# Opening in parts, the experts' bias as one fp32r product, the residual sum on GpSimd, and refitted orders in an encoder block

### What does this kernel compute?

```python
h = patches(x) @ tok_W.T + tok_b                    # 32 x 784 x 64
h = concatenate([h, txt], axis=1)                   # 32 x 816 x 64
n = layernorm(h)
Q, K, V = n @ Wq + bq, n @ Wk + bk, n @ Wv + bv
h = h + softmax(Q @ K.T / 8) @ V
n = layernorm(h)
logits = softmax(relu(n @ router_w1 + router_b1) @ router_w2 + router_b2)
top_w, top_i = top_k(logits, 2)
share = softmax(top_w)
expert_e = relu(relu(n @ w1[e] + b1[e]) @ w2[e] + b2[e]) @ w3[e] + b3[e]
h = h + sum over the two chosen e of share_e * expert_e
```

### What was edited?

- The opening is cut into parts, each with a semaphore of its own. The token weights are loaded behind the first band of image 0; query and first-layer weights, and the text of image 0, come next; the 21 loads of the experts' later weights move behind the load of image 1. ScalarE issues half of the pixel loads of images 0, 1 and 2. `prepare` becomes six functions on PE and eight on VectorE, and VectorE's first `total1` no longer stands behind all of them. ScalarE runs one small activation early (`warm`).
- The experts' bias becomes one fp32r product of 128 partitions x 408 columns. For this the 12 share rows of 408 tokens are read back from `share_rows` three times more, into rows 0, 32 and 64 of `raw_shares`; ScalarE rounds them to `shares` (`shares_high`), VectorE puts the rounding's rest into the third block (`shares_low`), and `b3` holds the bias in matching blocks.
- The residual sum of attention moves from VectorE to GpSimd.
- The orders of all engines' calls in every step, and the lists of PSUM banks, are refitted. In `steady`, PE's `expert_bias` moves from behind `hidden2(S, 4)` to ahead of `scores_t(S, 6)`; in `drain_5` to behind `hidden2(S, 5)`.

```diff
             def body(S):
+                if 0 < S.at < RING:
+                    load_text(S)
                 if Step(S.at + 1).runs("X"):
-                    load_image(Step(S.at + 1))
-                if S.runs("X"):
+                    load_image(Step(S.at + 1), range(BAND))
+                if S.at == 0:
+                    load_weights()
+                if S.at >= RING and S.runs("X"):
                     load_text(S)
...
+                    if S.has("T", 1):
+                        sp.wait_ge(shares_split, S.count("T", 1, back=1))
+                    for first in BIAS_ROWS:
+                        sp.dma_start(raw_shares[first:first + 2 * E_, :], share_rows[k].rearrange("h e t -> (h e) t")
+                                     ).then_inc(shares_loaded, 16)
...
+            def residual(S):
+                if S.runs("P"):
+                    for i in range(2):
+                        wait_read(pool, use(S, "attn", i))
+                    if S.has("P", RING):
+                        wait_read(pool, USES[S.at - 1, ("back",)])
+                    pool.tensor_tensor(h2[:, S.ring("P"), :], attn[:, :], h1[:, S.ring("P"), :],
+                                       ALU.add).then_inc(h2_ready, 1)
...
             def expert_bias(S):
                 if S.runs("F"):
-                    wait_read(pe, last_use(S, "weights"))
+                    pe.wait_ge(shares_split, S.count("F", 1))
                     bank = take(S, "moe")
-                    for t in range(TT):
-                        for rows in HALVES:
-                            pe.matmul(bank[rows, t * ROWS:(t + 1) * ROWS], b3[:, t, rows], exact_t[:, S.side("F"), :],
-                                      start=(t == 0), stop=False)
+                    pe.matmul(bank[:, 0:HALF], b3[:, :], shares[:, :], start=True, stop=False)
...
             def fill_1(S):
-                prepare(S)
+                prepare_query(S)
+                prepare_first(S)
+                prepare_expert(S)
                 patches_turned(S)
+                prepare_score(S)
+                embed(S)
                 norm1_turned(S, 0)
                 norm1_turned(S, 1)
-                embed(S)
                 query(S)
+                prepare_bias(S)
...
+            def load_half(S):
+
+                b = S.image("X") + 1
+                rows = x[b, 0].rearrange("(t r p) (c w) -> r c t p w", t=TT, p=PATCH, w=2 * PATCH)
+                for i in range(BAND):
+                    for t in range(TT // 2, TT):
+                        act.dma_start(pixels[i * n:(i + 1) * n, b, t, :].rearrange("c (p w) -> c p w", p=PATCH),
+                                      rows[i, :, t]).then_inc(pixels_loaded[b], 16)
...
+            def shares_high(S):
+                if S.runs("F"):
+                    act.wait_ge(shares_loaded, 48 * S.count("F", 1))
+                    if S.has("F", 1):
+                        act.wait_ge(chunks_done, S.count("F", CHUNKS, 1, back=1))
+                    act.activation(shares[0:96, :], raw_shares[0:96, :], ACT.Copy).then_inc(shares_rounded, 1)
...
             def fill_0(S):
+                load_half(S)
                 patches_copy(S)
+                load_first(S)
...
+            def shares_low(S):
+                if S.runs("F"):
+                    dve.wait_ge(shares_rounded, S.count("F", 1))
+                    low = slice(BIAS_ROWS[2], 96)
+                    dve.tensor_tensor(shares[low, :], raw_shares[low, :], shares[low, :].bitcast(F32), ALU.subtract
+                                      ).then_inc(shares_split, 1)
...
             def fill_1(S):
-                prepare(S)
+                prepare_turned(S)
                 total1(S)
+                prepare_eyes(S)
+                prepare_first(S)
                 variance1(S)
+                add_bias(S)
+                prepare_expert(S)
+                prepare_score(S)
                 low1(S, 0)
                 low1(S, 1)
-                add_bias(S)
+                prepare_spread(S)
+                prepare_router(S)
+                prepare_bias(S)
```

More of the change, by code:

```diff
@@ L58 @@
 STEADY_USES = (
[L59 to L83, removed]
+    ("A", ("scores", 0, 0), 0),
+    ("A", ("scores", 0, 1), 2),
+    ("A", ("scores", 1, 0), 7),
+    ("A", ("scores", 1, 1), 4),
+    ("B", ("scores_t", 0, 0), 5),
+    ("B", ("scores_t", 0, 1), 1),
+    ("P", ("attn", 0), 6),
@@ new lines @@
+    ("P", ("attn", 1), 3),
+    ("T", ("router",), 0),
+    ("X", ("patches",), 5),
+    ("A", ("scores", 2, 0), 2),
+    ("A", ("scores", 2, 1), 1),
+    ("B", ("scores_t", 1, 0), 7),
+    ("B", ("scores_t", 1, 1), 4),
+    ("A", ("keys", 0), 6),
+    ("A", ("keys", 1), 3),
+    ("A", ("scores", 3, 0), 2),
+    ("A", ("scores", 3, 1), 5),
+    ("B", ("scores_t", 2, 0), 7),
+    ("B", ("scores_t", 2, 1), 0),
+    ("T", ("logits",), 4),
+    ("F", ("hidden1", 2), 3),
+    ("F", ("hidden1", 3), 6),
@@ L98 @@
[L98 to L114, removed]
@@ L115 @@
-    ("P", ("norm2",), 3),
-    ("T", ("weights",), 6),
+    ("F", ("hidden2", 2), 4),
+    ("A", ("scores", 5, 0), 0),
+    ("A", ("scores", 5, 1), 2),
+    ("B", ("scores_t", 3, 0), 1),
+    ("B", ("scores_t", 3, 1), 3),
+    ("B", ("scores_t", 4, 0), 6),
+    ("B", ("scores_t", 4, 1), 5),
+    ("F", ("hidden1", 4), 7),
+    ("F", ("hidden1", 5), 4),
+    ("B", ("scores_t", 5, 0), 0),
+    ("B", ("scores_t", 5, 1), 1),
+    ("A", ("scores", 6, 0), 3),
+    ("A", ("scores", 6, 1), 2),
+    ("E", ("norm1", 0), 6),
@@ new lines @@
+    ("R", ("back",), 5),
+    ("E", ("norm1", 1), 7),
+    ("X", ("embed",), 4),
+    ("F", ("moe",), 3),
+    ("B", ("scores_t", 6, 0), 2),
+    ("B", ("scores_t", 6, 1), 0),
+    ("T", ("hidden1", 0), 5),
+    ("T", ("hidden1", 1), 1),
+    ("E", ("query", 0), 6),
+    ("E", ("query", 1), 7),
+    ("F", ("hidden2", 3), 2),
+    ("F", ("hidden2", 4), 0),
+    ("B", ("blend",), 6),
+    ("F", ("hidden2", 5), 2),
+    ("A", ("shift",), 0),
+    ("P", ("norm2",), 5),
+    ("T", ("weights",), 2),
@@ new lines @@
+        ("A", ("scores", 3, 1), 4),
+        ("A", ("scores", 4, 0), 2),
+        ("A", ("scores", 4, 1), 1),
+        ("A", ("scores", 5, 0), 3),
+        ("A", ("scores", 5, 1), 5),
+        ("X", ("patches",), 6),
+        ("A", ("scores", 6, 0), 1),
+        ("A", ("scores", 6, 1), 0),
+        ("X", ("embed",), 6),
+        ("E", ("norm1", 0), 5),
+        ("E", ("norm1", 1), 2),
+        ("A", ("shift",), 0),
+        ("E", ("query", 0), 4),
+        ("E", ("query", 1), 2),
+    ),
+    (
+        ("A", ("keys", 0), 1),
+        ("A", ("keys", 1), 0),
+        ("A", ("scores", 0, 0), 4),
+        ("A", ("scores", 0, 1), 6),
+        ("B", ("scores_t", 0, 0), 7),
+        ("B", ("scores_t", 0, 1), 2),
+        ("A", ("scores", 1, 0), 3),
+        ("A", ("scores", 1, 1), 5),
+        ("B", ("scores_t", 1, 0), 1),
+        ("B", ("scores_t", 1, 1), 0),
+        ("A", ("scores", 2, 0), 7),
+        ("A", ("scores", 2, 1), 4),
+        ("X", ("patches",), 2),
+        ("A", ("scores", 3, 0), 6),
+        ("A", ("scores", 3, 1), 1),
+        ("B", ("scores_t", 2, 0), 3),
+        ("B", ("scores_t", 2, 1), 0),
+        ("B", ("scores_t", 3, 0), 5),
+        ("B", ("scores_t", 3, 1), 2),
+        ("B", ("blend",), 7),
+        ("A", ("scores", 4, 0), 4),
+        ("A", ("scores", 4, 1), 3),
+        ("B", ("scores_t", 4, 0), 6),
+        ("B", ("scores_t", 4, 1), 0),
+        ("A", ("scores", 5, 0), 5),
+        ("A", ("scores", 5, 1), 1),
+        ("E", ("norm1", 0), 2),
+        ("E", ("norm1", 1), 4),
+        ("A", ("scores", 6, 0), 3),
@@ L197 @@
         ("A", ("scores", 0, 0), 6),
[L198 to L205, removed]
+        ("A", ("scores", 0, 1), 4),
+        ("A", ("scores", 1, 0), 3),
+        ("A", ("scores", 1, 1), 5),
+        ("X", ("patches",), 0),
+        ("B", ("scores_t", 0, 0), 1),
@@ new lines @@
+        ("B", ("scores_t", 0, 1), 2),
+        ("P", ("attn", 0), 4),
+        ("P", ("attn", 1), 3),
+        ("B", ("scores_t", 1, 0), 7),
+        ("B", ("scores_t", 1, 1), 6),
+        ("A", ("scores", 2, 0), 5),
+        ("A", ("scores", 2, 1), 0),
+        ("B", ("scores_t", 2, 0), 1),
+        ("B", ("scores_t", 2, 1), 2),
+        ("A", ("scores", 3, 0), 4),
+        ("A", ("scores", 3, 1), 3),
+        ("A", ("scores", 4, 0), 7),
+        ("A", ("scores", 4, 1), 5),
+        ("B", ("scores_t", 3, 0), 6),
@@ new lines @@
+        ("B", ("scores_t", 3, 1), 1),
+        ("B", ("scores_t", 4, 0), 0),
+        ("B", ("scores_t", 4, 1), 2),
+        ("A", ("scores", 5, 0), 4),
+        ("A", ("scores", 5, 1), 3),
+        ("A", ("keys", 0), 6),
+        ("A", ("keys", 1), 7),
+        ("X", ("embed",), 5),
+        ("B", ("scores_t", 5, 0), 1),
+        ("B", ("scores_t", 5, 1), 4),
+        ("A", ("scores", 6, 0), 0),
+        ("A", ("scores", 6, 1), 6),
+        ("B", ("scores_t", 6, 0), 2),
+        ("B", ("scores_t", 6, 1), 7),
@@ new lines @@
+        ("E", ("norm1", 0), 3),
+        ("E", ("norm1", 1), 5),
```

(387 more changed lines are left out.)

1335 lines of the change are left out of this document (527 added, 808 removed).

### What did one profiled run look like?

One profiled execution on the slowest core, in us unless ns is written; L12 is line 12 of the kernel. 1 busy time (PEld: TensorE's weight loads), 2 busy tenths in 40 slices (PEclk: granted clock), 3 DMA queues, 4 the chain that ended last, 5 costly groups with the idle time before them and its releaser, 6 DMA issues.

```text
span 949.9 us, 22891 instructions
## 1 busy us (share of the span) xinstructions
PE 899.2 (95%) x7322; PEld 583.3 (61%) x7322; DVE 743.5 (78%) x2085; ACT 517.0 (54%) x1217; POOL 414.6 (44%) x482
## 2 busy tenths in 40 slices
PE   1389999999999999999999999999999999999996
PEld 1276656666666666666666666666766666656542
DVE  0368778888888888888898888888988888788573
ACT  0046656565565655555666655655656556555431
POOL 2246644455444544555445444554444445433220
PEclk9999999999999999999999999999999999999999
DMA  2111033332233333332233333322333332202343
GB/s 29 17 17 17 7 64 62 71 71 59 43 60 73 73 63 71 72 69 44 50 72 73 66 69 71 69 51 42 71 73 71 65 71 67 55 22 63 76 108 78
DMA packets 159888, 56.11 MB, mean 59 GB/s; under 512 B 121627, under 2 KB 159772, under 8 KB 159772
## 3 DMA queue, kind: packets, MB, share of 16 engines
q1 hardware_dynamic: 157064, 54.37, 29.1%
q10 hardware_dynamic: 2708, 0.28, 0.2%
HBM read 47.27 MB, written 7.31 MB: 57 GB/s over the span
## 4 chain that ended last, share of the span: by engine, by line
PE 86%; DVE 3%; DMA 3%; SPq 2%; issue 2%; POOL 2%; ACT 1%; DVEq 0%; POOLq 0%; ACTq 0%
PE work L1176 15%; PE work L1150 15%; PE work L1192 14%; PE work L1210 7%; PE work L1137 7%; PE work L1161 6%; PE work L1290 3%; PE work L1308 3%; PE work L1202 2%; PE work L1219 2%; PE work L1268 2%; PE work L1247 2%; DMA spread<-share_rows 2%; PE work L1332 2%; PE work L1256 1%
## 5 line engine op out<-in xcount | busy, mean ns | idle before, releaser
L1807 ACT ACTIVATE probs<-work 128x408 f32<-128x408 f32 (+1 forms) x448 | 210.2, 511 | 117.1 <-PE work L1150 115.3
L2442 DVE TENSOR_REDUCE row_max<-work 128x1 f32<-128x408 f32 (+1 forms) x448 | 238.6, 572 | 13.0 <-PE work L1161 11.8
L1176 PE MATMUL work<-probs,keys 128*64 128x408 f32 x896 | 173.0, 509 | 0.0
L974 POOL TENSOR_TENSOR max_diag<-ident,minus_max 128x512 fp32r<-128x512 f32 (+2 forms) x96 | 60.0, 639 | 243.1 <-DVE minus_max L2453 243.0
L1192 PE MATMUL work<-act,w 128*64 128x408 f32 x768 | 153.3, 515 | 2.1 <-DVE scaled L2465 2.0
L1820 ACT ACTIVATE act<-work 128x408 f32<-128x408 f32 x192 | 97.5, 515 | 79.6 <-PE work L1192 62.0
L2465 DVE SCALAR_TENSOR_TENSOR scaled<-work,minus_b,spread 128x408 f32<-128x408 f32 x192 | 118.9, 635 | 10.3 <-DMA spread<-share_rows 6.1
L944 POOL TENSOR_TENSOR rstd<-var,minus_half 102x8 f32<-102x8 f32 x64 | 104.8, 1638 | 49.9 <-DVE var L2339 49.9
L1176 PEld LDWEIGHTS work<-probs,keys 128*64 128x64 f32 x896 | 61.2, 137 | 74.6 <-issue 73.0
L1161 PE MATMUL work<-x_hi,query_hi 64*128 64x408 f32 x448 | 95.8, 399 | 2.2 <-DVE row_max L2442 1.4
L2337 DVE TENSOR_REDUCE squares<-sq 102x8 f32<-102x512 f32 x64 | 43.3, 677 | 68.9 <-POOL sq L937 68.8
(11 more groups left out here) (154 smaller groups left out, 1614.1 us busy)
## 6 DMA issues: line engine op xcount, KB each, us to landing
spread<-share_rows SPq DMA_DIRECT2D x128, 306.0 KB, 5.5
pixels<-in_x SPq DMA_DIRECT2D x882, 7.0 KB
out<-result SPq DMA_DIRECT2D x32, 196.0 KB
share_rows<-exact_t SPq DMA_DIRECT2D x32, 19.1 KB, 1.4
h<-in_txt SPq DMA_DIRECT2D x32, 8.0 KB
out<-result SPq DMA_DIRECT2D x32, 8.0 KB
pixels<-in_x ACTq DMA_DIRECT2D x14, 7.0 KB
w<-in_L_ffn_expert_w SPq DMA_DIRECT2D x4, 48.0 KB
```

The lines of the kernel that those rows point to most:

```text
L1176: mm = pe.matmul(bank[h * D:(h + 1) * D, 0:HALF], keys[:, S.ring1(stage), t, :], probs[:, S.prob(stage, t), h * HALF:(h + 1) * HALF], star ...
L1807: act.activation(probs[0:n, S.prob("B", t), h * HALF:(h + 1) * HALF], take_from(u)[0:n, 0:HALF], ACT.Exp, scale=SCALE).then_inc(drained[u. ...
L2442: dve.tensor_reduce(row_max[0:n, t, h:h + 1], work[u.bank][0:n, 0:HALF], AX.X, ALU.max).then_inc(drained[u.bank], 1)
```

### How fast was the old version?

| | |
|---|---|
| time, median of three (lowest to highest) | 954.35 us (954.08 to 954.77) |
| the profiled execution's own time, and its span | 951.72 us, 949.9 us |
| busy: PE, VectorE, ScalarE, GpSimd | 899.2, 743.5, 517.0, 414.6 us |
| PE's share of the chain that ended last | 86% |

### What was predicted before the run?

The prediction took TensorE to bound the steady steps and a chain to bound the opening. From 954.35 us it took 13 for the bias and 14 for the opening, giving 927 us, range 916 to 939.

### Faster or slower?

The edit cost 0.71% of the run time.

The changed kernel takes 961.22 us (median of six, 957.52 to 964.86), the kernel before, with further runs beside it, 954.22 us (952.07 to 955.34). The ratio is 1.0071, 95% interval 1.0044 to 1.0098: 0.7% slower, where 927 us were forecast. The profiled execution of the changed kernel took 958.36 us, with a span of 956.6 us, from its first instruction to its last.

The account below looks back on a forecast made before the run.

Parts of the forecast that it names:

- The opening: Before the first scores: early text and query weights move totals to near 24 us, scores near 38; some 14 us won.
- The bias product: Experts' bias on TensorE: one fp32r product replaces 0.875 us an image, saving 0.53 each, 16.8 in all, counted as 13.
- the router's second pass: An fp32r product on TensorE of the new bias product's shape, taking 0.349 us, used to price it.
- The step that failed: Steady steps: TensorE is the bound, so its savings count one for one; work moved between VectorE, ScalarE, GpSimd does not show.
- The end: Behind the spread of the last shares, which takes 6.84 us: three extra reads may add 1 us.
- The way named for a slower time: Each of 32 steps: read-back, rounding, subtraction hold TensorE 1.3 us; 42 us less 27 won, about 969; chance of slower 0.03.
- Residual sum and orders at nothing: Residual sum moved from VectorE, not the bound, to GpSimd, and the refitted orders: each counted as nothing.

Follow-up runs that it names:

- the two calls late: Changed kernel with ScalarE's rounding and VectorE's subtraction of the shares moved later: steady step alone 948.72 us; draining too, with TensorE's bias later in drain_4, 943.63 us.

### Why was the prediction wrong?

The main cause: the experts' bias now hangs on a read-back from HBM that lands 4.9 to 6.8 us (median 5.3) after its last issue, because SyncE issues it behind the four loads of `spread`, 306 KB each. ScalarE's rounding stands in its order where the data have not landed, and VectorE's subtraction where the rounding is not done. Both engines hold all their later calls for it, and TensorE runs out of free banks and inputs. With the three reads issued ahead of the `spread` loads, and nothing else altered, the kernel took 935.9 us instead of 961.2; they then land 1.6 to 1.7 us after the last issue in 30 of 32 steps, and ScalarE does not wait for them once. That is 25 of the 34 us between forecast and result, and 935.9 lies inside the stated range.

The groups of the changed kernel that carry the waits, the rounding and the subtraction (busy us, mean ns, idle us just before them and what ended it):

```profile
L1944 ACT ACTIVATE shares<-raw_shares 96x408 fp32r<-96x408 f32 x32 | 17.4, 543 | 57.5 <-DMA raw_shares<-share_rows 57.5
```
```profile
L2603 DVE TENSOR_TENSOR shares<-raw_shares,shares 32x408 fp32r<-32x408 f32 x32 | 18.4, 575 | 25.4 <-ACT shares L1944 25.0
```

That is 1.8 us an image on ScalarE, an engine that is busy 54% of the time. The Trainium skill (Perfetto Trace Analysis, Tensor Engine Instruction) says that ScalarE, VectorE and GpSimd are strict FIFO, while TensorE can pull weight loads ahead; the trace agrees for ScalarE, where two exponentials behind the rounding start only after the 2.61 us of its wait at 744 us.

Point by point:

- **The opening was right.** The prediction had the totals move from 38.8 to about 24 us, the scores from 53.2 to about 38, and 14 us won. They came at 18.2 and 36.5; the router's first product came at 85.8 instead of 99.5 us, 13.7 us earlier, and 11.9 of it were left at the router's product of the fifth image. From totals to scores it was 18.3 us and not the 14.4 assumed unchanged; that totals six us earlier than estimated made up for it is luck.
- **The bias product was right in the steady steps, in part by luck.** The prediction had 0.53 us less of TensorE's time an image, 0.875 less 0.349 (the row it calls the router's second pass is its third product), and counted 13 us in all. By the calls' modelled ends, the step spends 0.19 us on the new product and spent 0.70 on the old ones, 0.51 less: both terms were some 0.17 us too long, and the excess fell out of the difference. With the read-back issued first the steady step is 26.52 us against 27.00 before: 0.48 won an image. But of the 13 us that kernel keeps only 4.5 against the one with the bias as before (935.9 and 940.5 us): by their profiled executions it wins 11 us in 22 steady steps, and loses 6 at the end and 1 in the opening.
- **The step that failed** is the premise that TensorE alone bounds the steady steps, so that work moved between VectorE, ScalarE and GpSimd does not show: VectorE had 29 of 200 us to spare. The spare time was there, but what was added was a wait at a fixed place in the orders of ScalarE and VectorE, and the sum put that wait at nothing. In the steady steps it cost TensorE about 0.4 us at `hidden2` (the experts' second layer) and 0.37 at a piece of `hidden1` (their first), and ate the 0.51 won: 27.20 us a step instead of 27.00.
- **The end was mis-sized.** The prediction gave the reads 1 us once, behind the last spread. ScalarE stands 1.9 to 4.9 us for them at each of the last six images, four of these reads lie on the chain that ended last with 4.9 to 5.2 us each, and the stretch from the 27th router product to the end grew from 148.4 to 162.5 us. With the bias computed as before, and all else as changed, it was 148.5: the whole 14 us comes with the new bias and its read-back. With the reads issued first it was 154.6, so 8 of the 14 are the order of the issues.
- **The way named for a slower time was the right one, near in size and far too small in its chance.** It was the wait for read-back, rounding and subtraction, priced at 1.3 us in each of 32 steps, 42 us against 27 won, with a chance of 0.03. Measured against the kernel with the bias as before it costs 20.8 us net; with the product's own gain of 0.5 us an image, 16 us, I estimate 37 us gross, the two calls' own work included. Its spread was another: 0.68 us in a steady step (27.20 against 26.52 with the reads first), more in the draining.
- **Residual sum and orders at nothing: right.** On GpSimd the sum takes 1280 ns where VectorE took 682, and with the old bias the steady step is 27.01 us against 27.00 before.

What stays open: with the reads issued first the last stretch is still 154.6 us, 6 us above the kernel before. One wait of TensorE for the shares, 3.3 us, and two spells at the lower clock stand in it; no run split them further. Nor did a run put the reads first and the two calls late at once, or issue the reads from another queue.

### What carries over to other kernels?

Ahead of putting a DMA result into the order of an engine, read from the trace when it lands and not only when it is needed: an engine with half its time free still blocks its neighbour if it waits at the wrong place in its order. Small loads that are awaited soon belong ahead of large ones on the same queue; here the order of seven issues on SyncE was worth 25 us of 961. And when a change has a gain and a new wait in one, price the wait per step by the nearest load in the trace (`spread`, 5.5 us to landing) and ask which calls stand behind it.

### What did the runs show of the hardware?

The 19.1 KB reads need 4.9 to 6.8 us from the last issue when four loads of 306 KB were issued just ahead of them, and 1.6 to 1.7 us in 30 of 32 steps when they go first, although from 400 to 600 us the sixteen DMA engines are busy a third of the time (0.33). Going first moved the landing by 6.6 us; the four issues alone, some 0.6 us each, would have been 2.4.

Busy time hid the stalls: in the stretch from 400 to 600 us the changed kernel shows 198.73 us of TensorE busy, the kernel with the reads first 200.00, and yet 1554 and 1613 matmul records. Ends of matmuls are modelled, a matmul of 408 columns is shown with 350 to 510 ns while pairs follow each other every 180 to 340, and so gaps of some tenths of a us vanish. The Trainium skill (Perfetto Trace Analysis, Tensor Engine Instruction) says that this end is an estimate and not a measurement; these counts agree. Starts of calls, or records per stretch, are the better measure; by the starts a step took 27.20 and 26.52 us.

A stop can also cost clock. After the 3.16 us that TensorE stood still from 825.3 us, the timeline of the changed kernel has

```profile
828.47 0.71 PE L1233 MATMUL work<-shifted_hi,x_hi 64*128 64x408 f32 x2 [3.16 <-DVE row_max L2571]
828.98 0.54 PE L1233 MATMUL work<-shifted_hi,x_lo 64*128 64x408 f32 x2
829.32 0.54 PE L1233 MATMUL work<-shifted_lo,x_hi 64*128 64x408 f32 x2
```

where the same products are shown with 0.35 us elsewhere, and pairs follow every 0.34 us instead of 0.18 to 0.19: the granted clock was at 1.2 GHz from 827.4 us for 6.8 us. Two more such spells, at 912.7 and 946.8 us, each came behind a stop of TensorE, of 2.0 and 3.1 us. Not every stop had one: none followed the 2.0 us at 926 us of the kernel before. In all the changed kernel ran 17.1 us of its span at this level and the kernel before 3.4.
